# Attention kernel: operand loads begun one by one at set tiles of the head before, and the low parts of the probabilities made on GpSimd alone

## The edit

The loads of a head are no longer released together at the end of the head before last. They are issued during the head before, as soon as that head's 2nd tile is weighed (q1 and k1, high parts), the 5th (q1 high and k1 low for the other rows), the 8th (q2, k2), the 11th (v high) and the 15th (v low). The loads of the second head of all still start at once. In addition all p_low tiles are computed on GpSimd, and none on VectorE.

```diff
--- before.py
+++ after.py
@@ -446,8 +446,10 @@
 ROUND_SLOT = {("high", 0): 4, ("high", 1): 5, ("low", 0): 6, ("low", 1): 7}
 OP_SLOT = {0: 9, 1: 10, 2: 11, 3: 15, 4: 16, 5: 17}
 ADD_SLOT = {0: 13, 1: 19}
-LOW_DVE = (3,)
-LOW_POOL = (0, 1, 2)
+
+LOAD_TILE = (2, 5, 8, 11, 15)
+LOW_DVE = ()
+LOW_POOL = (0, 1, 2, 3)
 WO_UNITS = 16
 WO_SLOT = {w: 12 + 3 * w // 2 for w in range(WO_UNITS)}
 
@@ -701,20 +703,26 @@
 
         @block.sync
         def _(sp):
-            def load_head(i, p, kind):
+            def load_head(i, p, kind, during=None):
+
 
                 row = i + kind * PAIRS // 2
 
-                reached(sp, scored, count(i, p, S_TILES, -S_TILES))
-                for dst, loaded, kept, key in (
-                        (q1[0:E], first_loaded, qk_h, False), (k1[0:E], first_loaded, qk_h, True),
-                        (q1[E:P], first_loaded, qk_h, False), (k1[E:P], first_loaded, qk_l, True),
-                        (q2[0:E], second_loaded, qk_l, False), (k2[0:E], second_loaded, qk_h, True)):
+                def at(tile):
+                    if during is not None:
+                        sp.wait_ge(weighed, count(*during, S_TILES, tile))
+
+                for dst, loaded, kept, key, tile in (
+                        (q1[0:E], first_loaded, qk_h, False, LOAD_TILE[0]), (k1[0:E], first_loaded, qk_h, True, None),
+                        (q1[E:P], first_loaded, qk_h, False, LOAD_TILE[1]), (k1[E:P], first_loaded, qk_l, True, None),
+                        (q2[0:E], second_loaded, qk_l, False, LOAD_TILE[2]), (k2[0:E], second_loaded, qk_h, True, None)):
+                    if tile is not None:
+                        at(tile)
                     src = kept[bass.ds(row + key * (B * 4), 1), p * E:(p + 1) * E, :].rearrange("a e t -> (a e) t")
                     sp.dma_start(dst[:, p, :].bitcast(F32), src).then_inc(loaded[p], 16)
 
-                reached(sp, weighed, count(i, p, S_TILES, -S_TILES))
-                for cols, kept in ((slice(0, E), v_h), (slice(2 * E, 3 * E), v_l)):
+                for cols, kept, tile in ((slice(0, E), v_h, LOAD_TILE[3]), (slice(2 * E, 3 * E), v_l, LOAD_TILE[4])):
+                    at(tile)
                     sp.dma_start(v[:, p, :, cols].bitcast(F32),
                                  kept[bass.ds(2 * i + p, 1)].rearrange("a p t e -> (a p) t e")).then_inc(v_loaded[p], 16)
 
@@ -735,7 +743,8 @@
                 for p in range(2):
                     of = kind if p == 0 else then
                     if of is not None:
-                        load_head(*((i, 1) if p == 0 else (i + 1, 0)), of)
+                        load_head(*((i, 1) if p == 0 else (i + 1, 0)), of,
+                                  None if first_head(i, p) else (i, p))
                     if isinstance(i, int) and i == 0 and p == 0:
 
                         for w in range(WO_UNITS):
```

## The computation

```python
def _masked_attention(xf, Wq, Wk, Wv, lookahead):
    q = jnp.einsum('bnd,hed->bhne', xf, Wq)
    k = jnp.einsum('bnd,hed->bhne', xf, Wk)
    v = jnp.einsum('bnd,hed->bhne', xf, Wv)
    scale = 1.0 / jnp.sqrt(jnp.asarray(q.shape[-1], q.dtype))
    s = jnp.einsum('bhqe,bhke->bhqk', q, k) * scale
    n = s.shape[-1]
    i = jnp.arange(n)
    mask = i[:, None] <= i[None, :] if lookahead else i[:, None] >= i[None, :]
    s = jnp.where(mask, s, jnp.finfo(s.dtype).min)
    p = jax.nn.softmax(s, axis=-1)
    return jnp.einsum('bhqk,bhke->bhqe', p, v)
...
    o = jnp.concatenate([o_lb, o_la], axis=1)
    o = o.reshape(B, T * F, D)
    out = jnp.einsum('bnd,od->bno', o, Wo)
...
x = x + _L0_conv_ref(_gn(x), ...)
```

## The kernel as it stood

| what | value |
|---|---|
| busy share of the span | PE 93%, PEld 74%, DVE 59%, ACT 47%, POOL 37% |
| busy in 1500 to 3300 us (1800 us) | PE 1710.81, DVE 1383.31, ACT 1144.07, POOL 1003.12 us |
| granted TensorE clock, mean of the run | 0.973 |
| PE idle before max L955, whole span | 124.1 us, 106.1 of it ended by DVE part_max L876 |
| p_low L684 on POOL | 960 tiles, 1208.7 us busy, mean 1276 ns |
| DMA, mean of the span | 99 GB/s |
| queue's issues of a head's operand loads (one head) | first at 2014.12 us, last at 2018.82 us |
| median us from issue to landing | q 8.0, k 11.1 (whole span); v 16.3 and 17.9 (2000 to 2140 us) |

### Its profile

One profiled execution on the slowest core, in us unless ns is written; L12 is line 12 of the kernel. 1 busy time (PEld: TensorE's weight loads), 2 busy tenths in 40 slices (PEclk: granted clock), 3 DMA queues, 4 the chain that ended last, 5 costly groups with the idle time before them and its releaser, 6 DMA issues.

```text
span 3382.3 us, 48803 instructions
## 1 busy us (share of the span) xinstructions
PE 3139.5 (93%) x14472; PEld 2518.3 (74%) x14472; DVE 1980.5 (59%) x3540; ACT 1582.9 (47%) x3173; POOL 1265.1 (37%) x996
## 2 busy tenths in 40 slices
PE   4999799799999789999999999999999899989998
PEld 3788688588888557777777777777777777777776
DVE  6212211411121288777777778788787777877785
ACT  2210111311111066666656666666666666665665
POOL 2000000200000145556545555566565555655564
PEclk9999899899999889999999999999999999999999
DMA  6546534543443635333433243335233423343330
GB/s 236 150 131 148 155 119 99 178 145 106 117 139 100 128 91 116 66 75 76 91 70 75 63 98 76 70 70 111 63 75 81 94 62 75 72 90 75 71 66 19
DMA packets 345293, 333.55 MB, mean 99 GB/s; under 512 B 275456, under 2 KB 275456, under 8 KB 332800
## 3 DMA queue, kind: packets, MB, share of 16 engines
q1 hardware_dynamic: 345088, 331.40, 40.3%
HBM read 213.91 MB, written 117.44 MB: 98 GB/s over the span
## 4 chain that ended last, share of the span: by engine, by line
PE 51%; DVE 9%; issue 5%; DMA 0%; ACT 0%; DVEq 0%; SPq 0%; ACTq 0%
PE rows L1020 11%; PE max L955 7%; PE acc L1002 6%; PE scores L988 6%; PE acc L1006 6%; PE acc L1004 6%; PE scores L983 6%; DVE part_max L876 3%; DVE o_full L924 2%; DVE p_low L684 2%; PE side L965 1%; PE scores L986 1%; DVE inv L903 1%; DVE inv L910 1%; DVE max L870 0%
## 5 line engine op out<-in xcount | busy, mean ns | idle before, releaser
L684 POOL TENSOR_TENSOR p_low<-probs,p_high 128x512 fp32r<-128x512 f32 (+2 forms) x960 | 1208.7, 1276 | 975.3 <-ACT p_high L809 968.2
L805 ACT ACTIVATE probs<-scores 128x512 f32<-128x512 f32 (+3 forms) x1280 | 686.6, 536 | 749.8 <-PE scores L988 642.9
L876 DVE TENSOR_REDUCE part_max<-max 128x1 f32<-128x512 f32 (+3 forms) x1280 | 766.0, 603 | 205.6 <-PE max L955 184.4
L809 ACT ACTIVATE p_high<-scores 128x512 fp32r<-128x512 f32 (+3 forms) x1280 | 682.7, 533 | 0.0
L955 PE MATMUL max<-k,q 128*128 128x512 f32 (+3 forms) x1280 | 490.1, 384 | 124.1 <-DVE part_max L876 106.1
L326 DVE TENSOR_TENSOR stage_l<-proj,stage_h 128x512 fp32r<-128x512 f32 x192 | 132.2, 690 | 683.2 <-ACT stage_h L318 659.3
L988 PE MATMUL scores<-q,k 128*128 128x512 f32 (+3 forms) x1280 | 493.6, 386 | 0.0
L318 ACT ACTIVATE stage_h<-proj 128x512 fp32r<-128x512 f32 x192 | 114.7, 599 | 804.2 <-PE proj L264 424.6
L1002 PE MATMUL acc<-p_high,v 128*128 128x512 f32 (+3 forms) x1280 | 474.0, 370 | 9.6 <-DVE p_low L684 9.6
L983 PE MATMUL scores<-q,k 128*128 128x512 f32 (+3 forms) x1280 | 477.6, 373 | 0.3 <-ACT p_high L809 0.3
L1006 PE MATMUL acc<-p_low,v 128*128 128x512 f32 (+3 forms) x1280 | 471.3, 368 | 0.0
(11 more groups left out here) (86 smaller groups left out, 4332.3 us busy)
## 6 DMA issues: line engine op xcount, KB each, us to landing
xs<-xT SPq DMA_DIRECT2D x64, 512.0 KB, 4.9
qk_h<-stage_h SPq DMA_DIRECT2D x128, 256.0 KB, 2.6
qk_l<-stage_l SPq DMA_DIRECT2D x128, 256.0 KB, 3.0
q<-qk_h SPq DMA_DIRECT2D x64, 512.0 KB, 8.0
k<-qk_h SPq DMA_DIRECT2D x64, 512.0 KB, 11.1
w_raw<-wqk SPq DMA_DIRECT2D x32, 512.0 KB, 4.1
v_h<-stage_h SPq DMA_DIRECT2D x64, 256.0 KB, 2.6
v_l<-stage_l SPq DMA_DIRECT2D x64, 256.0 KB, 3.1
```

The source lines that it names most:

```text
L684: eng.tensor_tensor(p_low[:, n % 4, part], probs[:, n % 4, part], p_high[:, n % 4, part].bitcast(F32), ALU.subtract).then_inc(done, 1)
L805: nc.scalar.activation(probs[:, n % 4, 0:cols], scores[n % 2][:, 0:cols], ACT.Exp, scale=SCALE).then_inc(exp_done, 1)
L809: nc.scalar.activation(p_high[:, n % 4, 0:cols], scores[n % 2][:, 0:cols], ACT.Exp, scale=SCALE).then_inc(high_act, 1)
L876: nc.vector.tensor_reduce(part_max[:, s % 2, at, m:m + 1], max_bank[n % 2][:, 0:cols], AX.X, ALU.max).then_inc(max_read, 1)
```

## On the chip

The edit saved 1.3% of the run time.

The kernel takes 3343.4 us (median of 4 runs, 3339.3 to 3344.9) against 3389.0 us before (median of 4 runs): 45.6 us less, ratio 0.9866, 95% interval 0.9849 to 0.9883. The span of the profiled execution is 3337.5 us, against 3382.3.

A forecast was written before the change was run, and what follows sets the result against it. TensorE was taken to pace attention at about 64.8 us a head, with all engines stopped at ten loop turns. Sum: 3388.7 - 81 + 15 - 13 + 5 = 3315 us, range 3292 to 3350.

The forecast's parts named there:

- The stall at the turns: Attention loops, ten turns: all engines stand still, 8.1 us each, 81 us; moving the loads leaves 1.5 us each, 15 us.
- code fetch: At the loop turns: the next iteration's code waits behind eight operand loads (4 MB) issued in one burst.
- the price of p_low on GpSimd: Attention stage: GpSimd needs 1.38 us a full tile against TensorE's 1.39, nearly level; 5 us charged.
- Relief: Each head's start: p_low leaving VectorE shortens the 1.1 us wait and shorter ones, some 0.4 us a head, 13 us.
- Charge: Last stage's 13 full tiles: GpSimd's lag of a few tenths is covered by scores running three tiles ahead; 5 us.

## Review

### Why the prediction was right, and where its sum was wrong

**The stall at the turns was read rightly, and taking it away is the main cause of the 45.6 us.** The prediction said that all engines stood still for about 7 to 8 us at ten turns of the loops because eight operand loads (4 MB) had just been issued, and that moving the loads would leave 1.5 us of 8.1 at each turn: 66 us in all. (Six of the eight were issued when VectorE's gap began, at 2017.95 us; the last two followed within 0.9 us.) With the loads moved and nothing else, the kernel took 3322.4 us instead of 3384.8: 62 us. A pair of heads with a turn fell from 137.7 to 131.5 us, and a pair without kept 129.7; so 1.7 us stay at a turn. With all loads still in one burst, but at tile 5 of the head before the one they serve, the kernel took the same 3321.5 us: the place matters, not the spreading.

**That it is code fetch is the best reading; no run isolates it.** What the runs show is that DMA traffic alone brings the gaps back: eight useless writes at the same place gave ten gaps without a releaser, half as long (3.9 us on VectorE), and 24 us of time, and none arose in straight code with the same writes. The traces show the instruction packets too. In the kernel before, the queue of instructions moved 3 packets in the ten microseconds around such a gap (2018 to 2028 us), between 318 of the loads; the last two came 5.5 to 6.6 us after VectorE had stopped. With the eight writes the last two came 1.8 to 2.3 us after it had stopped, with an empty queue 0.2 to 0.9 us, and each time VectorE went on 1.4 to 2.6 us behind them. The Trainium skill, "Runtime: NRT & Kernel Launch", section "Instruction fetch mechanics", says that a taken branch to code outside the small buffer of the sequencer forces a DMA fetch before execution goes on. The trace agrees: there are ten such gaps at the ten backward turns and none in between. That the fetch then waits behind the kernel's own transfers is my reading of the packets above.

**The step that failed is the price of p_low on GpSimd.** p_low is the low part of the probabilities; the change moved its fourth tile of every four from VectorE to GpSimd. The prediction took 13 us of relief for VectorE and charged 5 us for GpSimd, 8 us of gain together. The move alone, with the loads left as they were, made the kernel 20.2 us slower (3405.0 against 3384.8, ratio 1.0053, 1.0036 to 1.0070): the sign was wrong. Both terms were far too small, and the second more so:

- Relief: with the loads moved and the fourth p_low made by no engine, the kernel took 3286.3 us against 3322.4 with VectorE making it. VectorE's share of p_low was worth up to 36 us, 1.1 us a head, not 0.4. It is an upper bound, as TensorE is also spared its wait for that tile (7.7 us in all).
- Charge: from there to the changed kernel, where GpSimd makes it, it is 3343.4 - 3286.3 = 57 us (1.6% by the ratios to the kernel before, 0.9704 and 0.9866), not 5.

The charge was worked out from GpSimd's own pace, 1.38 us a tile against TensorE's 1.39. That comparison was sound as far as it went: GpSimd's tile stayed at 1.37 us, and TensorE's matmuls waited 0.4 us in all for its p_low. What was left out is what a GpSimd with fewer pauses does to VectorE. The product o_full (VectorE's division of a group's result by its row sums) went from 790 to 1145 ns and the product diagonal from 849 to 1078 ns; in the third group's divide the two o_full instructions took 2.83 us instead of 1.41, part_max, the maximum that TensorE waits for, came late, and TensorE got a new wait of about 1.05 us in every head. That wait makes some 30 of the 57 us. Before, every fourth tile was a pause of about 1.1 us for GpSimd, and that divide happened to fall into one. With GpSimd spared the fourth tile and VectorE's program unchanged, the wait was gone and the pair took 1.69 us. The evidence was in the trace before: at the head's start, where o_full met a busy GpSimd, its pair took 2.67 us already, and TensorE's 1.09 us wait stood behind it. I took that wait for something that less work on VectorE would shorten; with no p_low on VectorE and none in its place it was still 1.11 us, behind a pair of 2.88 us.

The Trainium skill, "SBUF — State Buffer", section "Who interferes with whom", says that a VectorE instruction with two SBUF inputs contends with a GpSimd instruction that reads SBUF, and that one with at most one SBUF input, outside the 2-port modes, does not. This case agrees in the main: o_full and diagonal (two inputs) got slower by 45% and 27%, part_max (679 and 680 ns) and the transpose (707 and 706 ns) did not. But o_low, with two inputs as well, went from 1013 to 836 ns, so a busier GpSimd did not slow every such instruction. The runs don't say on what in the overlap the price depends.

**The sum.** 62 us of gain and 20 us of loss make 42, against 45.6 measured. The predicted 74 us were 28 us too many: the p_low terms were off by 28 (20 us of loss instead of 8 of gain) and the loads by 4, and the two parts together came out 4 us better than their sum. The predicted time was 3315 us with a range up to 3350; that 3343.4 lies inside is owed to the width of the range and the right reading of the loads. For the p_low part it is luck.

**Still open:** how much traffic at a turn costs how much (eight writes gave 24 us, three nothing that can be told, since they were all but over in time); where within a head most of the 1.1 us lie that VectorE's own p_low costs, and the part of the 57 us that is not the new wait; and why o_low got shorter.

### What to carry to other kernels

When every engine has a gap at the same moment and the profile names no releaser, look whether a loop turns there and what the DMA queue was given in the few microseconds before; shift the big transfers to where the code runs straight; spreading them out as well brought nothing here. Before you give GpSimd a steady load of tensor-tensor work, list VectorE's instructions with two SBUF operands and ask which of them now run in GpSimd's pauses: here the price was paid there, and GpSimd's own speed did not show it. Two parts of one change should be priced apart, since here one gave 62 us and the other took 20 of them back.

### What the runs showed of the hardware

- A loop's turn stopped VectorE for 8.1 us when 4 MB of loads had been put in the DMA queue (some 215 GB/s), for 3.9 us with 4 MB of writes (400 GB/s), and for 2.3 to 2.5 us with the queue empty. I had not expected writes out of SBUF to drain twice as fast as the operand loads.
- The stall costs the clock as well. During TensorE's 6.8 us of idleness in the kernel before (2020.3 to 2027.15 us), the granted clock fell to 0.50 of full speed, which is 1.2 GHz, and TensorE worked at that for its first 3 us again (columns: stretch, its us, busy us of PE, PEld, DVE, ACT and POOL, granted clock, DMA share, GB/s):

```profile
2028.00:2030.00 2.00, 2.00 (x7) 1.71 (x7) 1.93 (x5) 1.41 (x3) 1.28 (x1) 0.50 1.04 211
2030.00:2032.00 2.00, 2.00 (x12) 1.62 (x11) 1.99 (x4) 1.44 (x4) 1.49 (x2) 1.00 1.26 189
```

With 2.6 us of idleness behind the useless writes it fell to 0.50 for some 3 us too (2532 to 2535 us); over the attention stage (1500 to 3260 us) the mean was 0.98 before and 1.00 after.
